# The first batches of a pairwise-product kernel: 32-row product tiles, five matmuls on zeros, and a separate path for batches 0 to 3

## The edit

Four things change at the start and in the head. The head's products read all 32 rows of a batch's tile (`(e + 1) * PAD` in place of `e * PAD + K`); the added rows are zeros. TensorE runs five 128x128 matmuls on a zeroed tile before it waits for `v`. The rows of `x` for batches 0 to 3 are loaded, each repeated over 64 (batches 0 and 1) or 32 partitions (2 and 3), and multiplied by the transposed `v` directly from PSUM (`pair_sides`), with no spread. Batches 0 and 1 are made together in four 128x256 halves, each in a bank of its own, one half of a batch moved by ScalarE and one by VectorE; batches 2 and 3 are made together on two tiles. From group 1 on the order is as before, with banks and counts shifted. Some memsets move from VectorE to GpSimd, and `head_pick` is made in three pieces.

```diff
+        FIRST_SPREAD, FIRST_HALVES, FIRST_WHOLE, HEAD_TURNED = bank[0], bank[1:5], bank[5:7], bank[7]
...
+        def act_count(n, o):
+            return o + 1 if n == 0 and o < 2 else HALVED + n * HEAD_EACH + o // 2 + 1
...
+        def dve_count(n, o):
+            return o + 1 if n == 0 and o < 2 else HALVED + n * HEAD_EACH + o // 2 + 1
...
+        def load_pair(engine, k, j):
+            rows = (H if k == 0 else 1) * PAD
+            engine.dma_start(x_pair[j * rows:(j + 1) * rows, k, :],
+                             x[2 * k + j:2 * k + j + 1, :].to_broadcast([rows, F])).then_inc(x_pair_loaded[k], DMA)
...
         def _(sp):
             sp.dma_start(v_sb[:, :, :], v.rearrange("(h p) k -> p h k", p=P)).then_inc(v_loaded, DMA)
+            load_pair(sp, 0, 1)
+            load_pair(sp, 1, 1)
...
-            sp.wait_ge(act_moved, 1)
-            store_head(0, 0, 1, early_stored)
-            sp.wait_ge(dve_moved, 1)
-            store_head(0, 1, 2, early_stored)
-            sp.wait_ge(act_moved, 2)
+            for j in range(2):
+                sp.wait_ge(act_moved, act_count(0, j))
+                sp.wait_ge(dve_moved, dve_count(0, j))
+                store_head(0, j, j + 1, early_stored)
+            sp.wait_ge(act_moved, act_count(0, 2))
             store_head(0, 2, 3, early_stored)
...
+            def make_first_pair():
+                pe.wait_ge(pair_sides_ready, 1)
+                for e in range(FOUR):
+                    rows, t = slice(e * PAD, (e + 1) * PAD), e % H
+                    mm = pe.matmul(FIRST_HALVES[e][:, 0, :], pair_sides[rows, 0, t::H], pair_sides[rows, 0, :],
+                                   start=True, stop=True)
+                    if t == H - 1:
+                        mm.then_inc(made, 1)
...
+            def make_second_pair():
+                pe.wait_ge(pair_sides_ready, 2)
+                for t in range(H):
+                    for e in range(2):
+                        rows = slice(e * PAD, (e + 1) * PAD)
+                        mm = pe.matmul(FIRST_WHOLE[e][:, t, :], pair_sides[rows, 1, t::H], pair_sides[rows, 1, :],
+                                       start=True, stop=True)
+                        if t == H - 1:
+                            mm.then_inc(made, 1)
...
-                        rows = slice(e * PAD, e * PAD + K)
+                        rows = slice(e * PAD, (e + 1) * PAD)
                         mm = pe.matmul(head_bank(n, 1 + e)[:, t, :], sides[n % 2][rows, t::H], sides[n % 2][rows, :],
                                        start=True, stop=True)
...
+            pe.wait_ge(idle_zeroed, 1)
+            for n in range(WARMING):
+                pe.matmul(FIRST_WHOLE[1][:, 0, 0:P], zeros[:, :], zeros[:, :], start=True, stop=True)
             pe.wait_ge(ident_ready, 1)
             pe.wait_ge(v_repeated, 1)
...
-            spread_head(0, head_bank(-1, 0)[:, 0, :])
...
-            for n in range(HEADS):
...
+            spread_head(1, FIRST_SPREAD[:, 0, :])
+            make_first_pair()
+            make_second_pair()
+            for n in range(1, HEADS):
                 head_group(n)
...
         def _(act):
+            load_pair(act, 0, 0)
+            load_pair(act, 1, 0)
             act.dma_start(x_sb[:, 0:F], x[0:CHUNK, :]).then_inc(x_first_loaded, DMA)
...
+            for j in range(2):
+                act.wait_ge(made, j + 1)
+                act.activation(head_out(0)[:, j, 0:F], FIRST_HALVES[2 * j][:, 0, :], ACT.Copy).then_inc(act_moved, 1)
...
         def _(dve):
+            dve.memset(zeros[:, :], 0.0).then_inc(idle_zeroed, 1)
...
+            for k in range(PAIRS):
+                dve.wait_ge(x_pair_loaded[k], 2 * DMA)
+                rows = slice(0, P if k == 0 else 2 * PAD)
+                dve.tensor_tensor(pair_sides[rows, k, :], HEAD_TURNED[rows, 0, :], x_pair[rows, k, :],
+                                  ALU.mult).then_inc(pair_sides_ready, 1)
             dve.tensor_copy(head_vT[:, :], HEAD_TURNED[:, 0, :]).then_inc(head_vT_ready, 1)
```

More of the change, by code:

```diff
@@ L35, in pairwise_interactions @@
     HEAD_BATCHES = HEADS * FOUR
+    PAIRS = FOUR // 2
+    HALVED = 1
     TURN_AT = 5
@@ L55, in pairwise_interactions @@
     MADE = HEADS * FOUR
-    MOVED = HEADS * HEAD_EACH
+    MOVED = HALVED + HEADS * HEAD_EACH
+    WARMING = 5
     linear_out = out[:, 0:F]
@@ L77, in pairwise_interactions @@
         head_vT = sb("head_vT", [P, F])
+        zeros = sb("zeros", [P, P])
+        x_pair = sb("x_pair", [P, PAIRS, F])
+        pair_sides = sb("pair_sides", [P, PAIRS, F])
         sides = [sb(f"sides{n}", [P, F]) for n in range(2)]
@@ L87, in pairwise_interactions @@
         bank = [ctx.enter_context(nc.psum_tensor(f"bank{n}", [P, H, F], fp32)) for n in range(BANKS)]
+        FIRST_SPREAD, FIRST_HALVES, FIRST_WHOLE, HEAD_TURNED = bank[0], bank[1:5], bank[5:7], bank[7]
+        FIRST_STEPS = BANKS - 1
         def head_bank(n, pos):
-            return bank[(HEAD_STEPS * n + pos) % BANKS]
-        HEAD_TURNED = head_bank(-1, FOUR)
+            return bank[(FIRST_STEPS + HEAD_STEPS * (n - 1) + pos) % BANKS]
         TURNED = head_bank(TURN_AT + 1, 2)
@@ L103, in bank_at @@
         def bank_at(i, pos):
-            return bank[(STEPS * i + pos) % BANKS]
+            return bank[(FIRST_STEPS + HEAD_STEPS * (HEADS - 1) + STEPS * i + pos) % BANKS]
+        idle_zeroed = sem("idle_zeroed")
         v_zeroed = sem("v_zeroed")
@@ L110, in pairwise_interactions @@
         w_loaded = sem("w_loaded")
+        x_pair_loaded = [sem(f"x_pair_loaded{n}") for n in range(PAIRS)]
         x_first_loaded = sem("x_first_loaded")
@@ L115, in pairwise_interactions @@
         ident_ready = sem("ident_ready")
+        head_pick_zeroed = sem("head_pick_zeroed")
         picks_zeroed = sem("picks_zeroed")
@@ L127, in pairwise_interactions @@
         head_spread = sem("head_spread")
+        pair_sides_ready = sem("pair_sides_ready")
         head_sides_ready = sem("head_sides_ready")
@@ L150, in store_head @@
                 sp.dma_start(rows.rearrange("b (p f) -> p b f", p=P), head_out(n)[:, e0:e1, :]).then_inc(done, DMA)
-            sp.wait_ge(act_moved, 1)
-            store_head(0, 0, 1, early_stored)
-            sp.wait_ge(dve_moved, 1)
-            store_head(0, 1, 2, early_stored)
-            sp.wait_ge(act_moved, 2)
+            for j in range(2):
[3 more added lines that the diff above has]
+            sp.wait_ge(act_moved, act_count(0, 2))
             store_head(0, 2, 3, early_stored)
-            sp.wait_ge(dve_moved, 2)
+            sp.wait_ge(dve_moved, dve_count(0, 3))
             store_head(0, 3, 4, stored[0])
-            sp.wait_ge(act_moved, 3)
-            sp.wait_ge(dve_moved, 3)
+            sp.wait_ge(act_moved, act_count(1, 0))
+            sp.wait_ge(dve_moved, dve_count(1, 1))
             store_head(1, 0, 2, early_stored)
-            sp.wait_ge(act_moved, 4)
-            sp.wait_ge(dve_moved, 4)
+            sp.wait_ge(act_moved, act_count(1, 2))
+            sp.wait_ge(dve_moved, dve_count(1, 3))
             store_head(1, 2, 4, stored[0])
             for n in range(2, HEADS):
-                sp.wait_ge(act_moved, (n + 1) * HEAD_EACH)
-                sp.wait_ge(dve_moved, (n + 1) * HEAD_EACH)
+                sp.wait_ge(act_moved, act_count(n, 2))
+                sp.wait_ge(dve_moved, dve_count(n, 3))
                 store_head(n, 0, FOUR, stored[n // TILES])
@@ L192, in _ @@
                                base=0, pattern=[[-1, P]], channel_multiplier=1).then_inc(ident_ready, 1)
-            pool.wait_ge(picks_zeroed, 1)
-            for g0, g1 in ((0, 2), (2, PER_HEAD)):
+            pool.memset(head_pick[:, 1, :], 0.0).then_inc(ident_zeroed, 1)
+            pool.wait_ge(ident_zeroed, 2)
+            for g0, g1 in ((1, 2), (2, PER_HEAD), (0, 1)):
+                if g0 == 2:
+                    pool.wait_ge(head_pick_zeroed, 2)
+                    pool.wait_ge(v_repeated, 1)
                 columns = head_pick[:, g0:g1, :].rearrange("p g (e k) -> p (g e) k", k=PAD)
@@ L199, in _ @@
                                    channel_multiplier=1).then_inc(head_pick_ready, 1)
+            pool.memset(pick[:, :, :], 0.0).then_inc(picks_zeroed, 1)
+            pool.memset(block_mask[:, :], 1.0).then_inc(picks_zeroed, 1)
             pool.wait_ge(v_loaded, DMA)
@@ L202, in _ @@
                              .to_broadcast([P, H, GROUP, K])).then_inc(v_wide_ready, 1)
-            pool.wait_ge(picks_zeroed, 2)
+            pool.wait_ge(picks_zeroed, 1)
             columns = pick[:, :, :].rearrange("p g (e k) -> p (g e) k", k=K)
@@ L208, in _ @@
                                channel_multiplier=1).then_inc(pick_ready, 1)
-            pool.wait_ge(picks_zeroed, 3)
+            pool.wait_ge(picks_zeroed, 2)
             for h in range(TILES):
@@ L235, in spread_head @@
                           start=True, stop=True).then_inc(head_spread, 1)
+            def make_first_pair():
[15 more added lines that the diff above has]
```

(67 more changed lines are left out.)

## The program it belongs to

```python
linear = w * x
vv = v @ v.T
inter = jnp.einsum('bi,bj,ij->bij', x, x, vv)
B = x.shape[0]
return jnp.concatenate([linear, inter.reshape(B, -1)], axis=1)
```

## Baseline

| | before |
|---|---|
| median of 3 runs | 348.57 us (348.47 to 348.62) |
| profiled execution: its time / span | 350.83 us / 349.0 us |
| TensorE matmul busy | 301.6 us (86%) |
| VectorE / ScalarE busy | 225.1 us (64%) / 175.4 us (50%) |
| DMA moved | 136.14 MB, mean 390 GB/s |
| first store issued (timeline) | 9.14 us |
| head products (timeline) | 6.43 to 48.2 us |

### Its profile

One profiled execution on the slowest core, in us unless ns is written; L12 is line 12 of the kernel. 1 busy time (PEld: TensorE's weight loads), 2 busy tenths in 40 slices (PEclk: granted clock), 3 DMA queues, 4 the chain that ended last, 5 costly groups with the idle time before them and its releaser, 6 DMA issues.

```text
span 349.0 us, 6375 instructions
## 1 busy us (share of the span) xinstructions
PE 301.6 (86%) x2196; PEld 231.3 (66%) x2196; DVE 225.1 (64%) x334; ACT 175.4 (50%) x314; POOL 8.2 (2%) x16
## 2 busy tenths in 40 slices
PE   5999999999999999999999999999999888950000
PEld 3989977777777777777777777777776665640000
DVE  4656666888777777778877777777776567540000
ACT  1443434666566666666566666665665555540000
POOL 4220000000000000000000000000000000000000
PEclk9999999999999999999999999999999999995555
DMA  6899997999999999999999999999999999999980
GB/s 118 324 378 369 376 374 298 419 414 419 419 418 415 423 416 423 421 422 420 420 421 420 420 415 416 420 419 419 419 419 418 421 420 415 420 417 423 422 355 23
DMA packets 26286, 136.14 MB, mean 390 GB/s; under 512 B 2464, under 2 KB 3616, under 8 KB 11936
## 3 DMA queue, kind: packets, MB, share of 16 engines
q1 hardware_dynamic: 26080, 135.78, 96.0%
q10 hardware_dynamic: 192, 0.16, 0.4%
HBM read 1.20 MB, written 134.74 MB: 389 GB/s over the span
## 4 chain that ended last, share of the span: by engine, by line
PE 69%; DMA 17%; DVE 1%; issue 1%; ACT 1%; ACTq 0%; DVEq 0%
PE bank L307 50%; DMA out_dram<-inter 16%; PE bank L265 9%; PE bank L295 8%; PE bank L234 3%; DVE fixed L400 1%; ACT inter L374 1%; DMA v_sb<-in_L_rec_v_dram 1%; DVE head_v L390 0%; DVE moving L399 0%; DVE inter L434 0%; PE bank L327 0%; PE bank L341 0%; DVE inter L419 0%; ACTq L372 0%
## 5 line engine op out<-in xcount | busy, mean ns | idle before, releaser
L307 PE MATMUL bank<-moving,fixed 64*128 64x256 f32 x1792 | 226.4, 393 | 5.6 <-DVE fixed L400 5.4
L307 PEld LDWEIGHTS bank<-moving,fixed 64*128 64x128 f32 x1792 | 176.6, 189 | 51.9 <-issue 29.6
L374 ACT ACTIVATE inter<-bank 128x512 f32<-128x512 f32 x280 | 156.5, 596 | 106.3 <-PE bank L307 86.9
L434 DVE COPY inter<-bank 128x512 f32<-128x512 f32 x168 | 114.3, 687 | 61.3 <-PE bank L307 37.9
L400 DVE TENSOR_TENSOR fixed<-bank,vT_blocks 128x1024 f32<-128x1024 f32 x56 | 68.0, 1215 | 0.0
L265 PE MATMUL bank<-sides 16*128 16x256 f32 x256 | 40.4, 664 | 0.0
L295 PE MATMUL bank<-x_sb,pick 32*128 (+1 forms) x110 | 38.7, 431 | 0.0
L265 PEld LDWEIGHTS bank<-sides 16*128 16x128 f32 x256 | 32.7, 315 | 2.0 <-DVE sides L396 0.5
L361 ACT ACTIVATE inter<-bank 128x512 f32<-128x512 f32 x32 | 17.4, 594 | 28.4 <-PE bank L265 28.4
L419 DVE COPY inter<-bank 128x512 f32<-128x512 f32 x32 | 20.6, 686 | 14.8 <-PE bank L265 14.8
L295 PEld LDWEIGHTS bank<-x_sb,pick 32*128 32x128 f32 x110 | 16.3, 185 | 18.5 <-issue 18.5
(11 more groups left out here) (21 smaller groups left out, 8.4 us busy)
## 6 DMA issues: line engine op xcount, KB each, us to landing
out_dram<-inter SPq DMA_DIRECT2D x126, 1024.0 KB, 19.3
out_dram<-inter SPq DMA_DIRECT2D x4, 256.0 KB, 2.7
out_dram<-inter SPq DMA_DIRECT2D x2, 512.0 KB, 3.2
x_rows<-in_r_x_dram SPq DMA_DIRECT2D x1, 512.0 KB, 9.1
out_dram<-linear SPq DMA_DIRECT2D x1, 512.0 KB, 7.5
x_sb<-in_r_x_dram SPq DMA_DIRECT2D x1, 480.0 KB, 8.4
w_rows<-in_L_rec_w_dram ACTq DMA_DIRECT2D x1, 128.0 KB, 6.7
x_sb<-in_r_x_dram ACTq DMA_DIRECT2D x1, 32.0 KB, 1.9
```

Source lines behind the costliest of these rows:

```text
L307: mm = pe.matmul(bank_at(i, pos)[:, t, :], fixed[i % 2][rows, 2 * two + t, :, :].rearrange("p q c -> p (q c)"), moving[i % 2][rows, :], st ...
L374: act.activation(inter[:, i, h, two * 2 * F:(two + 1) * 2 * F], bank_at(i, place(o))[:, :, :].rearrange("p t f -> p (t f)"), ACT.Copy).the ...
L434: dve.tensor_copy(inter[:, i, h, two * 2 * F:(two + 1) * 2 * F], bank_at(i, place(o))[:, :, :].rearrange("p t f -> p (t f)")).then_inc(dve ...
```

## A guess before measuring

The prediction took the output transfer, with DMA engines full almost everywhere from the first stores on, to bound the kernel. It summed 348.57 - 2.1 (hole at 56 us) - 0.8 (early holes) = 345.7 us, range 344.0 to 347.2.

## Measured

New time over old: 0.9927, so faster.

| | before | changed |
|---|---|---|
| median of 20 executions | 348.62 us | 347.64 us |
| lowest to highest | 348.40 to 350.88 us | 344.56 to 348.74 us |
| ratio to before | | 0.9927 (95%: 0.9904 to 0.9950) |
| profiled execution: its time / span | 350.83 / 349.0 us | 344.70 / 342.9 us |
| TensorE busy | 301.6 us | 284.1 us |

The ratio is not that of the two medians (0.9972) but lies nearer to that of the means, 349.25 and 347.00 us (0.9936); 348.62 x 0.9927 = 346.1 us. The median alone says little, because both kernels fall into bands. Of the kernel before, 14 executions lie at 348.4 to 349.0 us and 6 near 350.8 us. Of the changed kernel, 6 lie at 344.6 to 345.5 us (median 344.8) and 14 at 347.3 to 348.7 us (median 347.9). The two traces at hand when the result came were of the upper band of the kernel before and of the lower band of the changed one.

What follows compares the result with a forecast made beforehand.

Steps and rivals of the forecast that it cites:

- The output transfer sets the time; the other engines matter where the DMA queue is empty.: From the first stores to the end, DMA engines are full almost everywhere; TensorE, VectorE and ScalarE matter only where they starve them.
- A hole of 2.06 us at 56 to 59 us closes: -2.1 us.: At 56 to 59 us, head groups made faster than the transfer drains them build a reserve, closing the DMA hole: -2.1 us.
- The 32-row tiles lift the clock in the first ten microseconds of the head or so.: In the head, 32-row tiles, four side by side, fill the array, so TensorE's clock rises, probably in its first ten microseconds.
- Of 1.4 us of early holes half are gained: -0.8 us.: At 8 to 16 us, earlier first stores gain about half of 1.4 us of DMA holes, added loads considered: -0.8 us.
- Nothing was said of the rate.: In the head, the prediction counted no gain from a change in the rate at which stores drain.

## Review

### Why the prediction was right in its direction, near in its size by luck, and wrong in a main term

The outcome: the changed kernel took 344.6 to 345.5 us in 6 of 20 executions (its lower band) and 347.3 to 348.7 us in the other 14 (its upper band); the kernel before took about 348.6 us in 14 of 20 and 350.8 us in 6 (ratio 0.9927). **The main cause of this outcome is whether TensorE's clock is already up when the first products are made.** If it is, group after group reaches the DMA queue before it can run dry, and the head's stores drain at 400 GB/s in place of 374 from 16 to 40 us. If it is not, products take 629 ns up to 13 us, the queue is empty for about 1.0 us, and the stores drain at 377 GB/s although TensorE is fast soon after. Two more matmuls on zeros before the first product put all of six executions at 344.4 to 345.2 us, and leaving the five out put all of nine at 347.3 to 347.8 us. The 32-row tiles are not what makes the lower band: with 16-row products in the changed kernel 3 of 12 executions took 345.4 to 345.6 us. The tiles carry the smaller gain of the upper band: with the matmuls on zeros left out, the changed kernel took 347.39 us with 32-row products and 348.55 us with 16-row ones. Put into the kernel before alone, they gave 346.91 to 347.07 us, on the mean 347.0 us, the same as the whole change. On the mean the five matmuls on zeros and the direct path of batches 0 to 3 added nothing to the tiles: they win 2.2 us in 6 executions of 20 and lose 0.9 us in the other 14.

Step by step:

- *The output transfer sets the time; the other engines matter where the DMA queue is empty.* Right. The direct path of batches 0 to 3 alone issued its first store 1.9 us earlier and took 348.55 us, no less than before: the queue ran dry behind it.
- *A hole of 2.06 us at 56 to 59 us closes: -2.1 us.* This step failed. The hole was in the trace, but that trace was of a 350.83 us execution, 2.3 us above the median of 348.57 us, which stood in the table beside it. In an execution of 348.34 us the same kernel has DMA shares of 1.08 and 0.99 there: no hole, because products shortened at 51 to 52 us in place of 57 us. Against the median nothing was to be gained there. The hole belongs to the kernel before's band near 350.8 us, with 6 of 20 executions; closing it is worth on the mean an estimated 6/20 x 2.3 = 0.7 us, not 2.1.
- *The 32-row tiles lift the clock in the first ten microseconds of the head or so.* Right. Put alone into the kernel before, they lifted it at 12.6 us, with the head's products under way since 6.4 us. With 16-row products the clock fell back to 0.50 by 12 us and stayed there to 40 us, though TensorE was busy throughout; with 32-row products it was up by 15.5 us even in an execution of 347.30 us. The Trainium skill, page "TensorE: Matmul & The Clock Gate", Part 1, says that the clock follows how busy TensorE has been; here the busy time was full with either tile (4.00 of 4.00 us from 12 to 16 us), and only the height differed, so the measurement decides.
- *Of 1.4 us of early holes half are gained: -0.8 us.* Mis-sized in both bands. The GB/s of a stretch count loads too, and the change adds loads; so this goes by the output that the traces' DMA records show as sent. At 16 us that is 2.58 MB in the trace of 344.70 us and 2.21 MB in that of 347.30 us, against 2.16 MB in the kernel before (348.34 us): ahead by 0.42 MB, 1.0 us at 419 GB/s, and by 0.05 MB, 0.1 us.
- *Nothing was said of the rate.* This step failed too: the prediction put a change of the head's rate at nothing, without a reason. In the trace of 344.70 us it is 26 GB/s higher over 24 us: 0.62 MB, or 1.5 us. Together with the early bytes that is 2.5 of the 3.6 us between the traces of 348.34 and 344.70 us; another 0.17 MB, 0.4 us, comes between 40 and 60 us, and the rest lies in the last stores and is not explained. That an empty queue takes the rate away was tried directly: with a store held back so that the queue ran dry for 3.8 us, the rate was 402 GB/s before and 375 to 377 behind; with a hold that left work in the queue it stayed at 401 to 405 to the end of the hold at 28 us and was 386 from there to 40 us. The rate also sinks with no hold and no hole: from 400 GB/s to 380 at 40 to 44 us in the trace of 344.70 us. So an empty queue brings it down at once, but is not all that does.

So the forecast of 345.7 us is near 348.62 x 0.9927 = 346.1 us by luck, through two errors that partly cancel: a hole counted that most executions don't have, and a rise of the rate, in 6 of 20 executions, that was not seen. No execution took 345.7 us; the mean, 347.0 us, lies in the range of 344.0 to 347.2 us and the median, 347.64 us, above it, since two bands were not foreseen.

### What to carry to other kernels

Before a hole in a trace is counted as gain, compare the traced execution's own time with the median: a hole that only an upper band of times has is worth little. Try each part of a change alone: one line, the taller tiles, gave on the mean what the whole change gave. Where an early start decides between two regimes, make it certain rather than likely: two matmuls more, over in about a microsecond, moved the median from 347.64 to 344.84 us, more than the change itself did. And a queue that is kept full from the first store on can be worth more than the holes that it avoids, here 1.5 us from 16 to 40 us besides 1.0 us before.

### What the runs showed of the hardware

- The rate of one and the same pattern of stores (2 KB packets) depends on its past. It was 396 to 400 GB/s from 16 to 40 us where the DMA share had stayed at 0.94 or more from 6 us on (traces of 344.59, 344.70 and 345.36 us), 373 to 378 where the queue had run dry before 16 us, and 402 before and 375 to 377 behind a hole made by hand and refilled with five groups. It also sinks without a hole, to 378 to 380 GB/s at 40 to 44 us in those three traces. By the trace's DMA records, a packet's time from the 10th to the 90th percentile is 84 to 84 ns at 12 to 16 us and 84 to 92 ns at 38 to 42 us in the changed kernel's trace of 344.70 us, and 81 to 89 ns at 12 to 16 us in the kernel before (348.34 us). What makes the packets longer was not tried. In the main part, with 8 KB packets, all traced kernels run at about 419 GB/s.
- Before the first recorded change, the granted-clock column reads 1.00 whatever the clock is: head products took 629 ns at a reading of 1.00 (changed kernel, 347.30 us) and 629 ns at 0.50 (16-row tiles, where a change had been recorded). 629 ns goes with the lower level, 1.2 GHz, and 374 to 376 ns with 2.4 GHz; the durations tell, not the column.
- When the clock rises differs between executions of one kernel: at 4.7 and 15.5 us in the changed kernel's traces of 344.70 and 347.30 us, at 51.4 and 56.9 us in the kernel before's of 348.34 and 350.83 us. Some 3 us of 345 and 2.3 us of 349 go with it. The Trainium skill, page "TensorE: Matmul & The Clock Gate", Part 1, says that the moment varies from run to run; the traces agree that it does, here by 10.8 and 5.5 us.
